# Attention tiles: score products of tile t+2 moved behind the value products of tile t

### Which function is being tuned?

```python
x = x + xattn(layernorm(x), ctx, ctx, Wq, Wk, Wv, Wo, mask_BxS2, mask_BxSxS2)
x = x + ffn(layernorm(x), tile_sigs, W, b)

# xattn: 16 heads of 32
scores = einsum('nhqd,nhkd->nhqk', q, k) / sqrt(32)
scores = where(padding_mask, scores, -inf); scores = where(attention_mask, scores, -inf)
attn = softmax(scores);  attn = where(isnan(attn), 0, attn)
out = einsum('nhqk,nhkd->nhqd', attn, v) ... @ Wo.T

# ffn: each position has one of 8 weights, by its position code
idx = argmax(pe @ sign(tile_sigs).T);  out[b, s] = x[b, s] @ W[idx[s]].T + b[idx[s]]
```

### What was edited?

In each tile TensorE's queue has the scores of t+2 directly behind the value products of t, which stay behind the output projection of t-1. VectorE's queue has the masking of t+2 behind the residual of t-1 and `ot_low(t)`. ScalarE's and GpSimd's queues are as they were.

```diff
@@ short_vector, tiles()
                     if t + 1 < h.tiles:
                         row_sums(t + 1)
-                    if t + 2 < h.tiles:
-                        mask_scores(t + 2)
                     if t > 0:
                         residual(t - 1)
                     ot_low(t)
+                    if t + 2 < h.tiles:
+                        mask_scores(t + 2)
                     if t > 0:
                         y_moments(t - 1)
@@ short_tensor, tiles()
                     transpose_p(t)
-                    if t + 2 < h.tiles:
-                        scores(t + 2)
                     if t > 0:
                         project_o(t - 1)
                     weigh_v(t)
+                    if t + 2 < h.tiles:
+                        scores(t + 2)
                     if q == 0 and g + 1 < h.groups:
                         project_q(g + 1, 1)
```

### What does the profiler show before the change?

How to read it: one execution, slowest core, us unless ns; L and a number is a source line. 1 busy time by engine, 2 the same in 40 slices (tenths; PEclk the granted TensorE clock), 3 DMA queues, 4 the chain that set the end, 5 groups by cost and what they waited for, 6 DMA issues and landing times.

```text
span 945.7 us, 16909 instructions
## 1 busy us (share of the span) xinstructions
PE 875.9 (93%) x5416; PEld 697.7 (74%) x5417; DVE 726.5 (77%) x1028; ACT 432.3 (46%) x761; POOL 642.4 (68%) x833
## 2 busy tenths in 40 slices
PE   6999999999999999999999999999737988898897
PEld 4778887887888788788878887887525766677665
DVE  5999878888887888888787878878867665566565
ACT  5645554565555556555555655554462121112121
POOL 3687777576676857768685767765674666666674
PEclk9999999999999999999999999999987999999999
DMA  9513343424234342523434242322876777788783
GB/s 346 179 35 91 100 130 97 124 68 155 94 101 125 101 124 68 158 80 113 124 98 127 69 150 82 117 70 79 289 243 202 240 230 242 248 235 239 234 261 121
DMA packets 123124, 141.59 MB, mean 150 GB/s; under 512 B 16129, under 2 KB 89377, under 8 KB 120993
## 3 DMA queue, kind: packets, MB, share of 16 engines
q1 hardware_dynamic: 111296, 104.69, 35.4%
q0 software_dynamic: 11360, 35.66, 11.8%
q10 hardware_dynamic: 384, 0.21, 0.1%
HBM read 90.18 MB, written 51.90 MB: 150 GB/s over the span
## 4 chain that ended last, share of the span: by engine, by line
PE 77%; DVE 8%; SPq 5%; issue 5%; POOL 2%; DMA 1%; ACT 0%; DVEq 0%; POOLq 0%; ACTq 0%
PE pS L1429 26%; PE pA L1429 18%; PE pA L1710 13%; PE pS L1487 7%; PE pA L1510 6%; PE pT L1498 5%; SPq L1612 5%; PE pS L1455 1%; POOL wf_hl L310 1%; DVE s L1281 1%; DVE row L1277 1%; DVE s L1272 1%; DVE row L1287 1%; DMA xq<-x_scratch 1%; DVE y L1674 1%
## 5 line engine op out<-in xcount | busy, mean ns | idle before, releaser
L1710 PE MATMUL pA<-wf_hl,x_hi 128*128 x560 | 144.1, 400 | 42.4 <-DVE y L1674 21.4
L1710 PEld LDWEIGHTS pA<-wf_hl,x_hi 128*128 128x128 f32 x560 | 105.3, 191 | 72.6 <-issue 51.8
L1272 DVE TENSOR_TENSOR s<-pS,bias 128x1024 f32<-128x1024 f32 x64 | 77.8, 1215 | 80.8 <-PE pS L1487 80.1
L1651 ACT CAST x_hi<-x2t 128x512 fp32r<-128x512 f32 x70 | 43.5, 621 | 179.9 <-PE pA L1710 111.4
L1060 POOL TENSOR_TENSOR s<-s,row 128x1024 f32<-128x1024 f32 x64 | 121.7, 1902 | 2.3 <-DVE row L1292 2.3
L1632 POOL DMA_INDIRECT out_dram<-y,scatter_rows x70 | 79.4, 1135 | 62.8 <-DVE y L1674 47.5
L1176 ACT CAST ot_hi<-pA 128x512 fp32r<-128x512 f32 x64 | 37.6, 587 | 178.1 <-PE pA L1510 177.9
L1429 PE MATMUL pA<-wo_hi,ot_hi 128*128 128x512 f32 x256 | 108.8, 425 | 6.0 <-DVE ot_lo L1296 6.0
L1036 POOL TENSOR_SCALAR y_mom<-y_mom 128x1 f32<-128x1 f32 x64 | 13.8, 216 | 147.5 <-DVE y_mom L1312 146.1
L1281 DVE SCALAR_TENSOR_TENSOR s<-row,s 128x1024 f32<-128x1024 f32 x64 | 105.4, 1647 | 2.2
L1429 PE MATMUL pS<-xt_hi,wq_hi 128*128 128x512 f32 x256 | 104.3, 408 | 2.3 <-DVE wq_lo L1332 2.3
(11 more groups left out here) (126 smaller groups left out, 1921.3 us busy)
## 6 DMA issues: line engine op xcount, KB each, us to landing
xq<-x_scratch SPq DMA_DIRECT2D x280, 64.0 KB
xt_raw<-in_x_t SPq DMA_DIRECT2D x16, 1024.0 KB, 6.8
x<-in_x SPq DMA_DIRECT2D x64, 256.0 KB, 3.3
y_scratch<-y_biased SPq DMA_DIRECT2D x64, 256.0 KB, 2.1
x_scratch<-y_normal SPq DMA_DIRECT2D x64, 256.0 KB, 2.8
wf_hl<-in_wf SPq DMA_DIRECT2D x8, 1024.0 KB, 9.3
ctx_raw<-in_ctx_t SPq DMA_DIRECT2D x32, 128.0 KB, 2.7
mask_early<-in_mask SPq DMA_DIRECT2D x1, 1536.0 KB, 11.3
```

The source lines that it names most:

```text
L1272: dve.tensor_tensor(h.s_sb[:, t % h.c, :].rearrange("p (h k) -> p h k", h=H), pS[:, 0, :].rearrange("p (h k) -> p h k", h=H), h.bias[:, t ...
L1710: return pe.matmul(pA[:, r % 2, :], rows[:, r % 2, c * P:(c + 1) * P], w, start=first, stop=last)
```

### How fast was the old version?

| | us |
|---|---|
| median of 3 runs | 951.67 |
| the profiled execution, its own time | 947.52 |
| its span | 945.7 |
| TensorE matmul busy | 875.9 (93%) |
| VectorE busy | 726.5 (77%) |
| ScalarE busy | 432.3 (46%) |
| GpSimd busy | 642.4 (68%) |

### What was expected?

TensorE was taken as busy throughout 400 to 600 us, until a ring through ScalarE makes it wait. Losing 4.0 us per group, 56 over 14, less about 6 saved, gave 951.7 + 50, about 1,002; predicted 1,003 us, range 978 to 1,026.

### Faster or slower?

The edit cost 5.0% of the run time.

The kernel with the change takes 995.44 us (median of 10 runs, 994.09 to 1005.55), against 950.05 us for 10 runs of the kernel before: a ratio of 1.0501 by the means of the runs, with a 95% interval of 1.0467 to 1.0535. The change makes the kernel 45 us slower. Three of the ten runs took 1,003 to 1,006 us, at granted clocks of 0.963 to 0.965 where the other seven had 0.968 to 0.984, and they lift the mean above the median. The profiled execution after it took 993.85 us, its span is 992.1 us and its granted clock 0.970 (before: 945.7 us, 0.986).

A forecast was written before the change was run, and what follows sets the result against it.

The forecast's parts named there:

- The circle and its length: ScalarE's queue: ot_high, ot_lo, masking and exponential take 6.5 us; with copies and remaining value products, 12.0 us per turn.
- The fourth tile: Fourth tile of a group: a turn of 12.0 us against 9.31 from ot_high to ot_high, 2.7 us lost.
- The second and third tile together: Second and third tiles of a group, where the x cast delays ot_high: estimated 1.3 us lost together.
- The first tile: First tile of a group: no loss.
- The saving of 6 us: TensorE's waits for ot_lo: about 6 us saved.
- The way in which it might have ended on the other side: ScalarE's idle time and slack in later copies absorb the shift; only ot_lo waits go, about 946 us; faster 0.05.

### Why the prediction held, and where it was off

The main cause of the 45 us is that the masking of the scores, and with it the exponential, now comes behind the value products, while ScalarE's queue keeps its order. The exponential stands ahead of the copies in that queue; ScalarE idles 4.4 us for it in every tile, and the copies, pt_copy (the copy of the transposed probabilities out of PSUM) last, come that much later, so that TensorE waits 51.7 us in all for pt_copy, most of it after the copies of the fourth tile of each group (2.44 us in a usual group), which has the most to copy. This closes a circle: value products, their high half (ot_hi) on ScalarE, their low half (ot_lo) and the masking on VectorE, exponential and copies on ScalarE, next value products. With the exponential moved behind the copies, and the rest of the change kept, the kernel took 943.88 us, 51.6 us less. With only the fourth tile's two group copies, of the keys and of a part of the queries, moved ahead of the exponential it took 956.64 us, and of the turns of a usual group the fourth alone changed by more than a few hundredths, from 11.66 to 9.15 us.

The forecast was 1,003 us in a range of 978 to 1,026; the time is 995.4 us. The direction and the mechanism, a circle through ScalarE's queue that is longest in the fourth tile, were right. Several terms of the sum were not, and that it came within 8 us is in part luck, as their errors partly cancelled:

- *The circle and its length.* The prediction put 6.5 us from the start of ot_hi to the end of the exponential. Measured: 402.38 to 408.52, 6.1 us. It had taken 3.8 to 4.1 us for the masking; the upper end is what the three steps' means before add up to, with the last step at 1.65 us. The masking took 3.65 us after: the last step's mean fell to 1.26 us, and 3 of its 64 executions took more than 1.3 us, where 50 had before.
- *The fourth tile* was put at 12.0 us for 9.31, a loss of 2.7 us. Measured: 11.66 us, a loss of 2.35 us.
- *The second and third tile together* were estimated to lose 1.3 us. This was an estimate, and relative to its size it is the term furthest off: the second lost 1.34 us, and the third came out 1.01 us shorter, since it is counted from an ot_hi that was late already; 0.33 us together.
- *The first tile* was to lose nothing; it gained 0.16 us. The group's loss is thus 2.5 us, not 4.0. The prediction had 56 us for 14 groups; 13 make 33 us, and the very first group lost only 0.85 us.
- *The last two groups* were left out, as they have fewer copies to make. But TensorE waits for pt_copy there too (up to 2.58 us), and has fewer projections to make, in the last group none of the next groups': they lost 4.5 and 3.9 us. The granted clock was low there as well, 0.50 to 0.57 in 708 to 710, 718 to 720 and 728 to 734 us; how much of the loss is due to it was not separated.
- *The saving of 6 us* on TensorE's waits for ot_lo is no term of its own. Of the 6.0 us, 4.5 went away, but these were four waits of the whole kernel, while the steady groups had none to save.
- *The clock* was not in the sum. In three of those 13 groups TensorE ran at half clock behind the 2.4 us wait for pt_copy, and that group and the next were together 1.4 us longer than usual, 4.3 us in all.

The way in which it might have ended on the other side, ScalarE's slack taking up the shift, was priced at 946 us. The slack did not take it up as the queue stood. With the exponential moved behind the copies, so that they could use that slack, the kernel came to 943.9 us. That this is near the price is in part luck: the price counted only the ot_lo waits, but a usual group, which had none of them, fell from 41.48 to 40.91 us.

The Trainium skill, PSUM — Partial Sum Buffer, section "Engine vs sequencer instructions", says that the queues of ScalarE, VectorE and GpSimd are strictly first in, first out. The trace agrees: the transposes of the keys had started at 391.70 us and took 0.66 us, but their copies started only at 396.76 us, behind the exponential that had waited 4.40 us.

### What carries over to other kernels?

When work is moved on one engine, follow its result into the other engines' in-order queues, and look at what stands *behind* its consumer there. A full engine with slack all around it can still be stopped by a circle, whose length is the sum of one step on each engine: add these up against the turn of the full engine, tile by tile. Here the fourth tile, with the most copies, lost 2.35 us, and the second, with the shortest turn, 1.34 us. The mend here was to reorder the consumer's queue as well, so that what is ready runs ahead of what must wait.

### What did the runs show of the hardware?

A wait of 2.4 us on TensorE was sometimes followed by a low clock. In the kernel after, the wait that ended at 401.25 us left the granted clock at 1.00, and the value products took 1.09 us. That of nearly the same length that ended at 445.26 us was followed by a granted clock of 0.50 from 445.0 to 447.2 us, which is the lower of the two levels, 1.2 GHz, and the same products took 1.97 us. The windows view (stretch, length, busy of each engine, granted clock, DMA share, GB/s) and TensorE's timeline:

```profile
401.00:402.20 1.20, 0.95 (x16) 0.88 (x16) 0.41 (x1) 0.59 (x2) 1.20 (x2) 1.00 0.55 195
445.00:447.20 2.20, 1.94 (x18) 1.64 (x18) 0.43 (x1) 0.61 (x2) 1.25 (x2) 0.50 0.70 212
```

```profile
445.26 1.97 PE L1510 MATMUL pA<-pt,vd 128*64 128x128 f32 x16 [2.46 <-ACT pt L1171]
447.17 1.73 PE L1487 MATMUL pS<-kd,qt 64*128 64x128 f32 x16
```

With only VectorE's masking moved and TensorE's order as before, TensorE waits twice in a group, 2.99 and 2.26 us, and the granted clock was 0.91 over whole stretches of 200 us. Why one wait is followed by it and the next is not stays open.

On TensorE itself the new order saves a little. Eight transposes took 0.96 us to the start of what followed them when that was the scores (429.52 to 430.48 before), and 0.79 us when it was the output projection (408.96 to 409.75 after). That is 0.17 us per tile; with the whole change kept and the exponential moved behind the copies, where TensorE is busy throughout, the first and fourth turns were 0.13 and 0.16 us shorter than before (11.50 and 9.15 us), and the kernel took 943.88 us against 950.73 us for the kernel before in the same rounds. That all of these 6.9 us come from TensorE's order is not shown.

The last masking step, one VectorE instruction of unchanged size with both operands in SBUF, took 1.65 us in the mean before and 1.26 us after, and 2.25 us in a third tile when only TensorE's order was changed. The Trainium skill, SBUF — State Buffer, section "SBUF: two separate sides", tells of a port pair that VectorE and GpSimd share: when VectorE reads two inputs from SBUF and GpSimd reads SBUF too, the instruction that starts first holds the pair to its end, and the other waits. Two places agree with it. The step of 2.25 us started at 437.00 us, after a GpSimd instruction of 436.88 us that took 1.29 us. In the third tile of the kernel after, the step started first, at 427.85 us, and took 1.22 us; the GpSimd instruction that followed at 427.90 us took 2.33 us, where the ones before it took 1.29 us. No run here took GpSimd's work away to show it.
